# A segment sum and maximum over sorted edges: thirteen edge tiles and nine node columns moved row by row, by two queues, over three row buffers

**Profile.** How to read it: one execution, slowest core, us unless ns; L and a number is a source line. 1 busy time by engine, 2 the same in 40 slices (tenths; PEclk the granted TensorE clock), 3 DMA queues, 4 the chain that set the end, 5 groups by cost and what they waited for, 6 DMA issues and landing times.

```text
span 1149.3 us, 23027 instructions
## 1 busy us (share of the span) xinstructions
PE 592.6 (52%) x5866; PEld 510.2 (44%) x5869; DVE 751.3 (65%) x1930; ACT 346.8 (30%) x1778; POOL 856.7 (75%) x896
## 2 busy tenths in 40 slices
PE   6889877373774444444467557444402323500046
PEld 6788767372674433334357247443402222400024
DVE  7999977778763444334497576444489998732924
ACT  6333345252453232333205135332211221300013
POOL 4777777777777777777777777777777777777774
PEclk9999999999999999999999965555555555555559
DMA  2010012013110101101010110101425645003421
GB/s 94 14 38 14 15 38 101 14 37 144 35 38 13 36 13 39 34 15 36 13 36 15 37 30 20 37 13 37 159 61 210 256 161 183 19 13 126 181 80 46
DMA packets 41453, 71.89 MB, mean 63 GB/s; under 512 B 21574, under 2 KB 35574, under 8 KB 39704
## 3 DMA queue, kind: packets, MB, share of 16 engines
q1 hardware_dynamic: 10568, 28.76, 7.6%
q0 software_dynamic: 27936, 15.57, 6.1%
q10 hardware_dynamic: 2864, 26.67, 5.8%
HBM read 30.33 MB, written 40.60 MB: 62 GB/s over the span
## 4 chain that ended last, share of the span: by engine, by line
POOL 45%; DVE 17%; issue 17%; PE 15%; ACT 3%; DMA 2%; DVEq 0%; POOLq 0%
POOL sorted L554 42%; DVE hot_c L949 4%; POOL got L599 2%; DVE rs L1216 2%; ACT hot_t L630 2%; PE match L788 2%; DVE rs L1218 2%; PE entry_p L798 2%; PE hot_tp L773 2%; PE match L789 2%; PE entry_p L799 2%; PE steps_p L767 2%; PE misc_p L879 1%; PE misc_p L754 1%; DVE hot_c L953 1%
## 5 line engine op out<-in xcount | busy, mean ns | idle before, releaser
L554 POOL DMA_INDIRECT sorted<-rows,place x799 | 775.4, 970 | 254.1 <-issue 240.4
L641 ACT ACTIVATE rank_of<-match 128x128 bf16<-128x128 f32 x806 | 209.7, 292 | 330.5 <-PE match L789 227.6
L798 PE MATMUL entry_p<-part,hot_t 95*128 95x33 bf16 x806 | 112.9, 243 | 249.3 <-DVE part L988 249.2
L788 PE MATMUL match<-hot_t 128*128 128x128 bf16 x806 | 178.9, 310 | 97.3 <-ACT hot_t L630 97.3
L798 PEld LDWEIGHTS entry_p<-part,hot_t 95*128 95x128 bf16 x806 | 97.8, 126 | 263.3 <-DVE part L988 263.2
L630 ACT COPY hot_t<-hot_tp 128x1024 bf16<-128x1024 bf16 (+1 forms) x101 | 102.0, 1010 | 324.8 <-PE hot_tp L773 323.6
L789 PE MATMUL match<-before,ident_b 128*128 128x128 bf16 x806 | 181.8, 314 | 0.0
L641 ACT ACTIVATION_READ_ACCUMULATOR rank_of<-match 128x1 f32 x806 | 180.3, 224 | 0.0
L788 PEld LDWEIGHTS match<-hot_t 128*128 128x128 bf16 x806 | 116.3, 146 | 119.5 <-issue 112.7
L1002 DVE TENSOR_TENSOR place<-base,rank 128x8 f32 (+2 forms) x101 | 17.0, 169 | 211.2 <-POOLq L565 156.0
L789 PEld LDWEIGHTS match<-before,ident_b 128*128 128x128 bf16 x806 | 118.5, 147 | 0.3 <-issue 0.3
(11 more groups left out here) (173 smaller groups left out, 857.7 us busy)
## 6 DMA issues: line engine op xcount, KB each, us to landing
scanned<-rs ACTq DMA_DIRECT2D x4, 4096.0 KB, 15.9
sorted<-rows SPq DMA_DIRECT2D x896, 0.1 KB
rows<-in_edge_attr SPq DMA_DIRECT2D x20, 640.0 KB
sorted<-rows,place POOLq DMA_INDIRECT x799
xs<-sorted SPq DMA_DIRECT2D x4, 2048.0 KB, 9.9
feat<-scanned SPq DMA_DIRECT2D x500, 0.2 KB
scanned<-rs ACTq DMA_DIRECT2D x1, 4288.0 KB, 12.9
scanned<-rs ACTq DMA_DIRECT2D x1, 3584.0 KB
```

What stands on the lines that cost most here:

```text
L554: pool.indirect_dma_start(out=sorted_d[s], out_offset=bass.IndirectOffsetOnAxis(ap=place[0:n, slot, t:t + 1], axis=0), in_=rows[0:n, slot, ...
L641: ins = nc.scalar.activation(rank_of[:, par, t, :], match[h][:, (t % (BT // 2)) * P:(t % (BT // 2) + 1) * P], ACT.Relu, accum_out=rank[:, ...
L788: nc.tensor.matmul(o, hot_t[:, par, t, :], hot_t[:, par, t, :], start=True, stop=False)
L798: nc.tensor.matmul(o, hot_t[0:HI, par, t, :], part1[0:HI, par, :, t], start=True, stop=False)
```

**Old kernel.**

| | before |
|---|---|
| median of 3 (lowest to highest) | 1151.02 us (1149.79 to 1151.12) |
| the profiled execution's own time; its span | 1151.22 us; 1149.3 us |
| mean granted TensorE clock | 0.803 |
| busy: GpSimd | 856.7 us (75%), 896 instructions |
| busy: VectorE | 751.3 us (65%) |
| busy: TensorE matmuls | 592.6 us (52%) |
| busy: ScalarE | 346.8 us (30%) |
| chain that ended last | POOL 45%, DVE 17%, issue 17%, PE 15% |
| row issues on SP's queue | 896 edge rows, 500 node rows |

**Computes.**

```python
row = edge_index[0]                                   # src, 103125 keys below 3125
seg_sum = jax.ops.segment_sum(edge_attr, row, num_segments=N)
seg_max = jax.ops.segment_max(edge_attr, row, num_segments=N)
cnt = jax.ops.segment_sum(jnp.ones((E, 1)), row, num_segments=N)
seg_mean = seg_sum / jnp.maximum(cnt, 1.0)
seg_max = jnp.where(cnt > 0, seg_max, 0.0)
h = jnp.concatenate([seg_sum, seg_max, seg_mean, u[batch]], axis=1)   # batch is all 0
h = jax.nn.relu(h @ W1 + b1)
out = layernorm(x + h @ W2 + b2)                      # over 64 features
```

**Modification.** SP moves nine tiles in place of seven, ACT four; the places of these tiles are multiplied by 128 on VectorE so that the queue has byte addresses at hand. SP moves nine columns of nodes in place of four. The edge rows lie in three half-group buffers of five batches in place of two; the ring of places stays at ten batches. SP's steps are written out as a list, chunks from the third on are loaded by ACT's queue, the second join follows the last mend, the first batch is ranked earlier, VectorE's loops over pairs of batches are written out, and the last two node columns are blocks of their own.

```diff
-ROW_HALVES = tuple(range(2, 15, 2))
+RING_H = 3
+REST_SLOT = N_HALVES % RING_H * HALF
+ROW_BATCHES = (5, 10, 15, 21, 26, 31, 36, 86, 92)
+ACT_BATCHES = (40, 50, 60, 80)
 ROW_T = BT - 1
 ROW_N = 32
 PIECES = P // ROW_N
-NODE_S = 4
+NODE_S = 9
+NODE_RING = 4
+ROW_RING = 4
...
 PLAN = [("count", 0), ("place", 0, 7), ("count", 1), ("load", 0), ("place", 7, 12), ("heads", 0), ("place", 12, 15),
-        ("scan", 0, 0), ("place", 15, 16), ("carry", 0), ("place", 16, 20),
-        ("load", 1), ("place", 20, 25), ("mend", 0), ("place", 25, 32), ("count", 2), ("place", 32, 35), ("heads", 1),
-        ("place", 35, 39), ("place", 39, 45),
-        ("scan", 1, 0), ("place", 45, 46), ("scan", 1, 1), ("place", 46, 47), ("scan", 1, 2), ("place", 47, 48),
-        ("scan", 1, 3), ("carry", 1), ("load", 2),
+        ("scan", 0, 0), ("place", 15, 16), ("carry", 0), ("place", 16, 20), ("load", 1),
+        ("place", 20, 21), ("row_at", 0), ("place", 21, 22), ("row_get", 0), ("place", 22, 23), ("rows", 0, 0), ("place", 23, 24),
+        ("rows", 0, 1), ("place", 24, 25), ("mend", 0), ("place", 25, 26), ("rows", 0, 2), ("row_at", 1), ("place", 26, 27),
+        ("rows", 0, 3), ("row_get", 1), ("place", 27, 29), ("rows", 1, 0), ("place", 29, 30), ("rows", 1, 1), ("place", 30, 32),
+        ("rows", 1, 2), ("row_at", 2), ("rows", 1, 3), ("row_get", 2), ("count", 2), ("place", 32, 35),
+        ("rows", 2, 0), ("rows", 2, 1), ("rows", 2, 2), ("heads", 1), ("place", 35, 37), ("rows", 2, 3),
+        ("place", 37, 39), ("place", 39, 41), ("row_at", 3), ("place", 41, 42), ("row_get", 3), ("place", 42, 43), ("rows", 3, 0),
+        ("place", 43, 44), ("rows", 3, 1), ("place", 44, 45),
+        ("rows", 3, 2), ("scan", 1, 0), ("place", 45, 46), ("rows", 3, 3), ("scan", 1, 1), ("place", 46, 47), ("scan", 1, 2),
+        ("place", 47, 48), ("scan", 1, 3), ("carry", 1), ("load", 2),
         ("place", 48, 50), ("rest",), ("heads", 2), ("residual",), ("mend", 1), ("scan", 2, 0), ("scan", 2, 1), ("carry", 2),
-        ("join", 1, 0), ("mend", 2), ("join", 1, 1)]
+        ("mend", 2), ("join", 1, 0), ("join", 1, 1)]
 EARLY_J = 20
 
 
 POOL_PLAN = [("scatter", 0, 1), ("scatter", 1, 2), ("scatter", 2, 4), ("mend", 0), ("scatter", 4, 6), ("scatter", 6, 7), ("scatter", 7, 8),
              ("scatter", 8, 10), ("rest",), ("mend", 1), ("fetch", 0, NODE_S, NODE_S + 1), ("landed",), ("fetch", 0, NODE_S + 1, NODE_J),
-             ("fetch", 1, 0, EARLY_J), ("mend", 2), ("fetch", 1, EARLY_J, NODE_J), ("fetch", 2, 0, NODE_J)]
-
-BLOCKS = [4, 4, 4, 3, 3, 3, 2, 2]
+             ("fetch", 1, 0, NODE_J), ("mend", 2), ("fetch", 2, 0, NODE_J)]
+
+SP_PLAN = [('at', 0), ('get', 0), ('rows', 0, 0), ('rows', 0, 1), ('half', 3), ('rows', 0, 2), ('at', 1), ('rows', 0, 3),
+           ('get', 1), ('rows', 1, 0), ('rows', 1, 1), ('half', 4), ('at', 2), ('rows', 1, 2), ('get', 2), ('rows', 1, 3),
+           ('load', 0, 0), ('at', 3), ('rows', 2, 0), ('half', 5), ('get', 3), ('rows', 2, 1), ('rows', 2, 2),
+           ('rows', 2, 3), ('at', 4), ('rows', 3, 0), ('half', 6), ('get', 4), ('rows', 3, 1), ('rows', 3, 2),
+           ('rows', 3, 3), ('at', 5), ('half', 7), ('rows', 4, 0), ('get', 5), ('rows', 4, 1), ('node_at',), ('rows', 4, 2),
+           ('rows', 4, 3), ('half', 8), ('at', 6), ('rows', 5, 0), ('get', 6), ('rows', 5, 1), ('rows', 5, 2),
+           ('rows', 5, 3), ('half', 9), ('rows', 6, 0), ('rows', 6, 1), ('rows', 6, 2), ('rows', 6, 3), ('half', 10),
+           ('nodes', 0, 3), ('half', 11), ('nodes', 3, 7), ('half', 12), ('nodes', 7, 11), ('half', 13), ('nodes', 11, 15),
+           ('half', 14), ('nodes', 15, 19), ('half', 15), ('nodes', 19, 23), ('half', 16), ('nodes', 23, 27), ('half', 17),
+           ('at', 7), ('nodes', 27, 28), ('get', 7), ('nodes', 28, 29), ('load', 1, 0), ('load', 1, 1), ('rows', 7, 0),
+           ('half', 18), ('rows', 7, 1), ('rows', 7, 2), ('rows', 7, 3), ('at', 8), ('nodes', 29, 30), ('half', 19),
+           ('get', 8), ('nodes', 30, 31), ('rest',), ('rows', 8, 0), ('rows', 8, 1), ('rows', 8, 2), ('rows', 8, 3),
+           ('nodes', 31, 36), ('load', 2, 0), ('load', 2, 1)]
+
+BLOCKS = [4, 4, 4, 3, 3, 3, 2, 1, 1]
...
+            def rows_moved(n):
+
+                moved = by_row(n, n % RING_H)
+                for k in range(PIECES if moved else 0):
+                    sp.wait_ge(row_out[n % RING_H][k], 16 * ROW_N * moved)
+                for i in range(by_act((n + 1) * HALF)):
+                    sp.wait_ge(act_out[i], 16 * P)
+
             def load_half(n):
 
-                g, h = n // 2, n % 2
-                if n >= 2:
-                    sp.wait_ge(scattered, (n - 1) * HALF)
-                if n - 2 in ROW_HALVES:
-                    for k in range(PIECES):
-                        sp.wait_ge(row_out[h][k], 16 * ROW_N * by_row(n - 2, h))
+                h, old = n % RING_H, n - RING_H
+                if old >= 0:
+                    sp.wait_ge(scattered, (old + 1) * HALF)
+                rows_moved(old)
                 w = HALF * BT * FE
                 sp.dma_start(rows[:, HALF * h:HALF * h + HALF, :, :].rearrange("p a b c -> p (a b c)"),
                              edge_main[:, n * w:n * w + w]).then_inc(rows_in[h], 16)
...
+            def store_places(i):
+
+                sp.wait_ge(row_b_ready, i + 1)
+                sp.dma_start(row_at_d[i, :].rearrange("(p n) -> p n", n=1),
+                             row_b[:, i % ROW_RING:i % ROW_RING + 1]).then_inc(row_at_out, 16)
+
+            def load_places(i):
+
+                sp.wait_ge(row_at_out, 16 * (i + 1))
+                sp.dma_start(row_at[0:1, i % 2, :], row_at_d[i:i + 1, :]).then_inc(row_at_in, 16)
+
+            def row_piece(i, k):
+
+                b = ROW_BATCHES[i]
+                n = b // HALF
+                if k == 0:
+                    sp.wait_ge(row_at_in, 16 * (i + 1))
+                    sp.wait_ge(rows_in[n % RING_H], 16 * (n // RING_H + 1))
+                s = max(p for p in range(NP_) if FIRST[p] <= b)
+                flat = sorted_d[s].bitcast(U8).rearrange("(a n) f -> a (n f)", a=1)
                 _, at = nc.values_load_multi_w_load_instructions(
-                    row_at[0:1, n % 2, k * ROW_N:(k + 1) * ROW_N], engines=[mybir.EngineType.SP], min_val=0, max_val=P * M[s] - 1,
+                    row_at[0:1, i % 2, k * ROW_N:(k + 1) * ROW_N], engines=[mybir.EngineType.SP], min_val=0, max_val=(P * M[s] - 1) * 4 * FE,
                     skip_runtime_bounds_check_because="a place is a rank among the part's edges, below their number")
                 for r in range(ROW_N):
                     p = k * ROW_N + r
-                    sp.dma_start(flat[:, bass.ds(at[r] * FE, FE)], rows[p:p + 1, n % 2 * HALF, ROW_T, :]).then_inc(row_out[n % 2][k], 16)
+                    sp.dma_start(flat[:, bass.ds(at[r], 4 * FE)],
+                                 rows[p:p + 1, b % (RING_H * HALF), ROW_T, :].bitcast(U8)).then_inc(row_out[n % RING_H][k], 16)
...
-                    for t in range(ROW_T if k % HALF == 0 and b // HALF in ROW_HALVES else BT):
-                        scatter_tile(s, k, t, P)
+                    for t in range(ROW_T if b in ROW_BATCHES + ACT_BATCHES else BT):
+                        scatter_tile(s, k, b % (RING_H * HALF), t, P)
...
+            def load_chunk(s, c):
+                a, b = CHUNKS[s][c]
+                k = FIRST_CHUNK[s] + c
+                act.dma_start(xs[:, k % 2, 0:b - a, :].rearrange("p a b -> p (a b)"),
+                              sorted_d[s].rearrange("(p m) f -> p (m f)", p=P)[:, a * FE:b * FE]).then_inc(xs_in[k % 2], 16)
+
+            def store_places(i):
+
+                act.wait_ge(act_b_ready, i + 1)
+                act.dma_start(act_at_d[i, :].rearrange("(p n) -> p n", n=1), act_b[:, i:i + 1]).then_inc(act_at_out, 16)
+
+            def load_places(i):
+
+                act.wait_ge(act_at_out, 16 * (i + 1))
+                act.dma_start(act_at[:, :], act_at_d[i:i + 1, :]).then_inc(act_at_in, 16)
+
+            def row_piece(i, k):
+
+                b = ACT_BATCHES[i]
+                n = b // HALF
+                if k == 0:
+                    act.wait_ge(act_at_in, 16 * (i + 1))
+                    act.wait_ge(rows_in[n % RING_H], 16 * (n // RING_H + 1))
+                s = max(p for p in range(NP_) if FIRST[p] <= b)
+                flat = sorted_d[s].bitcast(U8).rearrange("(a n) f -> a (n f)", a=1)
+                _, at = nc.values_load_multi_w_load_instructions(
+                    act_at[0:1, k * ROW_N:(k + 1) * ROW_N], engines=[mybir.EngineType.Activation], min_val=0,
+                    max_val=(P * M[s] - 1) * 4 * FE,
+                    skip_runtime_bounds_check_because="a place is a rank among the part's edges, below their number")
+                for r in range(ROW_N):
+                    p = k * ROW_N + r
+                    act.dma_start(flat[:, bass.ds(at[r], 4 * FE)],
```

(169 more changed lines are left out.)

**Forecast.** GpSimd's issue of indirect moves was taken as the bound; 7.6 us (scatters), 6.3 us (fetches) and about 0.5 us (early ranking, shorter blocks) sum to 14.4 us, to 1136.6 us; with 1 us added for waits and traffic, 1137.5 us, 1130 to 1152 us.

**After the run.** Run time went up by 3.9%.

| | before | after |
|---|---|---|
| median (lowest to highest) | 1150.57 us (1149.79 to 1151.12) | 1195.38 us (1193.31 to 1197.77) |
| ratio, 95% interval | | 1.0391 [1.0363, 1.0418] |
| span of the profiled execution | 1149.3 us | 1195.6 us |
| mean granted TensorE clock | 0.803 | 0.623 |
| chain that ended last | POOL 45% | SPq 55% |

What follows compares the result with a forecast made beforehand.

Steps and rivals of the forecast that it cites:

- GpSimd bounds the kernel before, and a slot taken from it shortens the span one for one: On GpSimd's queue of indirect moves: 799 scatter slots of 1.27 us run without a gap into node fetches of 1.25 us.
- the six scatters less: On GpSimd: 13 tiles go row by row on SP and ACT where 7 did, saving 6 x 1.27 = 7.6 us.
- Five fetches less, 6.3 us: On GpSimd: nine node columns on SP in place of four take away 5 fetches of 1.25 us, saving 6.3 us.
- Late on, SP has nine pieces ..., at least 9 x 32 x 0.32 = 92 us, while GpSimd then still has some 102 scatters, 130 us: On SP, between the load of the rest and that of the last part: the added row issues stay hidden behind GpSimd.
- A loss of 20 us would give 1157 us: Strongest way to the other side: ACT pieces and second heads stage eat the lead, GpSimd starves, or SP loads late.
- SP reaches the last part's load late: On SP's queue, late on: one of the ways to the other side, under a loss of 20 us; chance of slower 0.16.
- ACT's pieces eat the lead of the placing: On ACT, which ranks the batches: its pieces and the second heads stage use up the lead of ten batches, about 100 us.
- GpSimd starves: On GpSimd: one of the ways to the other side, under a loss of 20 us, giving 1157 us; chance of slower 0.16.
- ACT's 16 pieces: On ACT: about 175 us or more, hidden by VectorE's waits of 156.0 and 42.4 us, the lead and the scans.
- The cost of a row: Row issue on a queue: 0.32 us at a byte address, 0.40 us at a row address.

**Why the prediction was wrong.**

**GpSimd bounds the kernel before, and a slot taken from it shortens the span one for one: right as long as SP is in time.** The kernel had 799 scatters of 1.27 us in a row and then the node fetches of 1.25 us. With the changed kernel cut to four node columns on SP, only the six scatters less were left of the gain, and the time was 1145.9 us against 1152.2 us before, 6.3 us where the forecast had 7.6 us.

**Five fetches less, 6.3 us: about right in size, with a small part given back.** With eight columns, four fetches less, and SP's loads in time the kernel took 1141.2 us against 1151.0 us before, 9.8 us less. Six scatters and four fetches had been priced at 12.6 us. One candidate for the missing 2.8 us is that the change moves the last five fetches of part 1 ahead of the last mend; GpSimd then idles 4.5 us behind that mend. No run tried this alone. Nine columns were tried in one other order only: the load of part 2 then went out 13.0 us after GpSimd's last scatter, and the kernel took 1149.5 us.

**What failed is the step on SP: "Late on, SP has nine pieces ..., at least 9 x 32 x 0.32 = 92 us, while GpSimd then still has some 102 scatters, 130 us".** These are the pieces between the load of the last few edges and the load of part 2. The step looked at this one window and priced only the rows. A piece, 32 rows moved one by one, costs 12.8 us, since its 32 addresses are first loaded into registers in 2.12 us, which makes 115 us. The pieces late in the kernel are dearer still, and the nine took 123 us (972 to 1095 us). That alone would have fitted into 130 us. Above all, the window began late, at 972 us instead of 917 us as in the run with four columns, and so the overlap was not there: GpSimd had 52 scatters left and had issued the last at 1057.6 us. SP was already behind by then: until the load of part 1 it had 57 pieces, 57 x 12.8 = 730 us, in the 788 us from 80 to 868 us. Before, it had 28 edge pieces of about 15.3 us and 2 node pieces, some 454 us, and SP waited for others in between. The prediction never added up SP's queue. The sum of its pieces up to the one load that VectorE waits for would have shown how full it was.

**The main cause.** The loads of the sorted chunks stand in SP's program order behind the node pieces, and SP came to them at 868.1 and 1095.4 us instead of 817.6 and 1047.0 us. VectorE waited 39.1 and 42.0 us for them, where it had waited 0.2 and 6.1 us. The first wait also delayed the places that SP and GpSimd needed next, by 6.8 and 19.2 us, but GpSimd's last scatter was still done 36.7 us before SP came to the second load; what held that load is SP's own queue. With all the work kept and only the loads put ahead of some node pieces, the kernel took 1149.5 us in place of 1195.4 us. How much of the loss each of the two loads makes was not measured apart.

**"A loss of 20 us would give 1157 us" named among its ways to the other side the right one, "SP reaches the last part's load late", and mis-sized it.** The load was 48 us late, not 20. The second way, that ACT's pieces eat the lead of the placing, did not come true. ACT's 16 pieces were hidden, as forecast: with four columns on SP and all ACT pieces in place GpSimd waited 12.9 us for places, as before (13.0 us), and with ACT's tiles given back to GpSimd the kernel was still at 1187.2 us in the one execution there is. The third, that GpSimd starves, came in part and as a consequence: it waited 34.1 us for places, 19.2 us of them at once behind the late scans.

**The cost of a row was right, where the DMA engines are little used.** The row at a byte address takes 0.32 us in the kernel after too, 10.2 us per 32. Up to 868 us the DMA engines have room, it is the issuing that is full. The Trainium skill says of this, in "DMA: Bandwidth & Descriptors", section "Issuing engines are not separate DMA queues", that initiating DMAs on several engines only saves the time the sequencer takes to initiate them, "which is usually small relative to the DMA itself". Here, with rows of 128 and 256 bytes, that time was what counted: the issue instruction alone is 0.228 us, and SP's queue was full with the DMA engines 15% busy. The section "Latency and other measured facts" of the same page puts the floor of such a register load at about 600 ns; with 32 addresses the trace has 2.12 us, above that floor. From 868 to 1095 us, with the DMA engines 40% busy, SP took 55.6 us for 128 rows and their addresses, where it had taken 48.0 us for 125 at 793 us; why is not shown.

**What to carry to other kernels.**

When work is moved from a full engine to a queue that looks idle, add up that queue's whole program, in order and with its register loads, up to each transfer that another engine waits for; a sum over one late window misses a backlog. The transfer that releases a stage belongs ahead of work that only the end needs: here the order alone was worth 46 us. If the trade is kept, the moved work has to be sized to what the queue can issue before that transfer: 8 columns in a good order gave 0.8% where 9 in the order of the change cost 3.9%.

**What the runs showed of the hardware.**

- Loading 32 addresses into the registers of SP took 2.03 to 2.20 us up to 868 us (median 2.12 us), as much as 6.6 row issues. The longest took 6.5 us, in the stretch from 868 to 1095 us.
- The multiplication in front of each edge row before, a register operation of 37 ns, together with its gap made the row 0.40 us; at a ready byte address it was 0.32 us.
- The granted clock of TensorE differed between executions of one kernel with next to no trace in the time. Twelve executions of the kernel before, measured together, had means from 0.594 to 0.994 at 1151.3 to 1155.7 us; the one at 0.594 took 1151.9 us and the two slowest were at 0.99. The changed kernel took 1193.3 us at 0.605 and 1197.8 us at 0.997. In the profiled execution of before the clock was at its upper level (2.4 GHz) to about 670 us and mostly at its lower (1.2 GHz) behind, in that of after mostly at the lower from about 260 us. TensorE's matmuls were busy 8.3 of the 20 us from 640 to 660 us before it fell there, and 29.4 of the 50 us from 200 to 250 us in the kernel after; the engine had the same work in both, and a scatter took 970 ns in both.
